# Softmax maxima ahead of the stack reads in the DMA queue, and the slots of the projections moved

### Which function is being tuned?

```python
x = layernorm(x + attn(x, x, x, ..., causal=True), ln1)
x = layernorm(x + attn(x, ctx, ctx, ..., causal=False), ln2)
rw = softmax(x @ router_w + router_b); top 2 of 8, softmax of those two
x = layernorm(x + sum_of_two_experts(gelu(x @ w1 + b1) @ w2 + b2), ln3)

def attn(q_in, k_in, v_in, ...):
    Q, Kp, V = projections with bias, 16 heads of 16
    scores = einsum("bqhd,bkhd->bhqk", Q, Kp) / sqrt(16)
    return softmax(scores) @ V @ wo + bo
```

### What was edited?

- SyncE places the second half's maxima first in a cycle, then reads the stacks of item c+2; before, it read those of c+3 at the end of the cycle.
- Both rows of a half (partitions 48 and 112) are written by one transfer.
- The second half is turned in slot 0 (before: slot 1) and negated in slot 0. The projections move: q in slots 0 and 1, k in 1 and 2, v in 2 and 3.
- The logits are computed in slot 4 in bank misc[2] and copied by ScalarE in slot 5; VectorE did it before in slot 2, with the bias added. The bias is now added once for all, ahead of the router's softmax. ScalarE's copy of v moves from slot 5 to 4.

```diff
@@ sync
             def place_maxima(it, half):
                 eng.wait_ge(act_m, 2 * it + half + 1)
-                for c in range(2):
-                    at = TILE * c + ROWS
-                    eng.dma_start(q_stack[it % NSTK][at:at + 1, 4 * half:4 * half + 4, :].bitcast(F32),
-                                  m_neg[half][it % 2][4 * c:4 * c + 4, :].bitcast(F32)).then_inc(m_placed[half][it % 2], 16)
+                eng.dma_start(q_stack[it % NSTK][ROWS:P:TILE, 4 * half:4 * half + 4, :].bitcast(F32),
+                              m_neg[half][it % 2][:, :].bitcast(F32)).then_inc(m_placed[half][it % 2], 16)
...
-                load, proj, smax, now = c + 5, c + 3, c + 1, c
+                load, proj, stacks, smax, now = c + 5, c + 3, c + 2, c + 1, c
                 if there(now):
                     place_maxima(now, 1)
+                if there(stacks):
+                    eng.wait_ge(bounced[stacks % 2], 64 * (stacks // 2 + 1))
+                    wait(eng, pe_t, NPAIR * (stacks - NSTK + 1))
+                    read_stack(stacks, 0, q_stack, ((0, 0, 2), (2 * HD, 0, 1)))
+                    read_stack(stacks, 1, k_stack, ((0, 0, 1), (HD, 0, 2)))
                 if there(load) and load > 0:
                     load_x(load)
...
                 if there(smax):
                     place_maxima(smax, 0)
-                if there(proj):
-                    eng.wait_ge(bounced[proj % 2], 64 * (proj // 2 + 1))
-                    wait(eng, pe_t, NPAIR * (proj - NSTK + 1))
-                    read_stack(proj, 0, q_stack, ((0, 0, 2), (2 * HD, 0, 1)))
-                    read_stack(proj, 1, k_stack, ((0, 0, 1), (HD, 0, 2)))
@@ scalar
-                    if p == 1 and there(now):
-                        minus_max(now, 1)
+                        if there(now):            # slot 0
+                            minus_max(now, 1)
...
+                    if p == 4 and there(proj):
+                        ...                       # v_aug <- misc[0], was in slot 5
                     if p == 5:
                         if there(smax):
                             minus_max(smax, 0)
+                        if there(norm - 1) and is_cross(norm - 1):
+                            it = norm - 1 - B
+                            eng.wait_ge(pe_lg, it + 1)
+                            a.activation(tables.lg[:, it * ST:(it + 1) * ST, :].rearrange("p t e -> p (t e)"),
+                                         misc[2][:, S:S + ST * E], ACT.Copy).then_inc(act_lg, 1)
@@ vector
-                    if p == 2 and there(norm - 1) and is_cross(norm - 1):
-                        ...                       # lg <- misc[0] + rb_row
@@ tensor
                     if p == 0:
                         if there(fin):
                             values(fin, G - 1)
+                        if there(now):
+                            wait(eng, dve_ct, done_cross(proj))
+                            wait(eng, act_v, done(proj - 1))
+                            max_rows(now, 1)
                         if there(proj):
                             ...
                             project(proj, "q", 2, 0, pe_q)
-                    if p == 1: logits (misc[0]); max_rows(now, 1); project q 1
-                    if p == 2: project k 0, k 1
-                    if p == 3: values(now, 0); project_values(proj, 0)
-                    if p == 4: project_values(proj, 1); values(now, 1); max_rows(smax, 0)
+                    if p == 1: project q 1, k 0
+                    if p == 2: project k 1; project_values(proj, 0)
+                    if p == 3: values(now, 0); project_values(proj, 1)
+                    if p == 4: values(now, 1); logits (misc[2]); max_rows(smax, 0)
                     if p == 5: ...
                             wait(eng, act_m, min(2 * done(now) + 1, 2 * ITEMS))
+                            wait(eng, act_lg, done_cross(norm - 1))
                             ...
                             output(fin, 0)
```

More of the change, by code:

```diff
@@ L111, in attention_program @@
         rw_sb = sb("rw_sb", [P, DC, E])
-        rb_row = sb("rb_row", [P, E])
         ident = tables.ident
@@ L193, in attention_program @@
         pool_res, pool_eps, pool_rstd, pool_z = sem("pool_res"), sem("pool_eps"), sem("pool_rstd"), sem("pool_z")
-        pe_x2t, pe_lg, act_x2t, dve_lg = sem("pe_x2t"), sem("pe_lg"), sem("act_x2t"), sem("dve_lg")
+        pe_x2t, pe_lg, act_x2t, act_lg = sem("pe_x2t"), sem("pe_lg"), sem("act_x2t"), sem("act_lg")
         tables_chain = sem("tables_chain")
@@ L272, in _ @@
             eng.dma_start(rw_sb[:, :, :], router[0].rearrange("(c p) e -> p c e", p=P)).then_inc(ld_rows, 16)
-            eng.dma_start(rb_row[:, :], router[1].partition_broadcast(P)).then_inc(ld_rows, 16)
+            eng.dma_start(tables.rb_row[:, :], router[1].partition_broadcast(P)).then_inc(ld_rows, 16)
             for c in CYCLES:
-                load, proj, smax, now = c + 5, c + 3, c + 1, c
+                load, proj, stacks, smax, now = c + 5, c + 3, c + 2, c + 1, c
                 if there(now):
                     place_maxima(now, 1)
+                if there(stacks):
[3 more added lines that the diff above has]
+                    read_stack(stacks, 1, k_stack, ((0, 0, 1), (HD, 0, 2)))
                 if there(load) and load > 0:
@@ L447, in minus_max @@
                 eng.wait_ge(pe_mt, 2 * it + half + 1)
-                wait(eng, m_placed[half][it % 2], 32 * (it // 2))
+                wait(eng, m_placed[half][it % 2], 16 * (it // 2))
                 bk = misc[0] if half else misc[2]
@@ L495, in _ @@
                         high_part(proj, "k", 1, pe_k, act_k)
+                    if p == 4 and there(proj):
+                        eng.wait_ge(v_ones, NSTK)
+                        eng.wait_ge(pe_v, done(proj))
+                        wait(eng, pe_av, G * (proj - NSTK + 1))
+                        a.activation(v_aug[proj % NSTK][:, :, :, 0:HD].rearrange("p t h d -> p (t h) d"),
+                                     misc[0][:, :].rearrange("p (k d) -> p k d", d=HD), ACT.Copy).then_inc(act_v, 1)
                     if p == 5:
@@ L705, in weights @@
                 if p % 4 == 0:
-                    eng.wait_ge(m_placed[p // 4][it % 2], 32 * (it // 2 + 1))
+                    eng.wait_ge(m_placed[p // 4][it % 2], 16 * (it // 2 + 1))
                 wait(eng, act_exp, NPAIR * it + p)
@@ L818, in _ @@
                             project(proj, "q", 2, 0, pe_q)
-                    if p == 1:
+                    if p == 1 and there(proj):
+                        project(proj, "q", 2, 1, pe_q)
+                        if proj in (0, B):
+                            eng.wait_ge(w_split, 2 if proj == 0 else 8)
                         wait(eng, dve_ct, done_cross(proj))
-                        wait(eng, act_v, done(proj - 1))
+                        wait(eng, act_x2t, done_cross(norm - 1))
+                        project(proj, "k", 1, 0, pe_k)
+                    if p == 2 and there(proj):
+                        project(proj, "k", 1, 1, pe_k)
+                        if proj == 0:
+                            eng.wait_ge(w_split, 3)
+                        wait(eng, act_m, 2 * done(now))
+                        wait(eng, act_v, done(proj - 1))
+                        if c == -2:
+                            eng.wait_ge(row_made, 2)
+                        project_values(proj, 0)
+                    if p == 3:
+                        if there(now):
+                            values(now, 0)
+                        if there(proj):
+                            project_values(proj, 1)
+                    if p == 4:
+                        if there(now):
+                            values(now, 1)
+                        wait(eng, dve_q, done(proj))
+                        wait(eng, dve_y, done(fin - 1))
                         if there(norm - 1) and is_cross(norm - 1):
@@ L825, in _ @@
                             for t in range(ST):
-                                dst = misc[0][:, S + t * E:S + (t + 1) * E]
+                                dst = misc[2][:, S + t * E:S + (t + 1) * E]
                                 for i in range(DC):
@@ L830, in _ @@
                             last.then_inc(pe_lg, 1)
[L831 to L858, removed]
                         if there(smax):
-                            wait(eng, dve_q, done(proj))
-                            wait(eng, dve_y, done(fin - 1))
                             max_rows(smax, 0)
@@ L903, in __init__ @@
         self.lg = sb("lg", [P, NT, E])
+        self.rb_row = sb("rb_row", [P, E])
         self.ident = sb("ident", [P, P])
@@ L1101, in _ @@
             wide = [P, NT, E]
+            then(v.tensor_tensor(lg[:, :, :], lg[:, :, :], tables.rb_row[:, :].unsqueeze(1).to_broadcast(wide), ALU.add))
             then(v.tensor_reduce(mx[:, :], lg[:, :, :], axis=AX.X, op=ALU.max))
```

### Where does the old version spend its time?

How to read it: one execution, slowest core, us unless ns; L and a number is a source line. 1 busy time by engine, 2 the same in 40 slices (tenths; PEclk the granted TensorE clock), 3 DMA queues, 4 the chain that set the end, 5 groups by cost and what they waited for, 6 DMA issues and landing times. The chain is left out here.

```text
span 1371.7 us, 32449 instructions
## 1 busy us (share of the span) xinstructions
PE 1167.9 (85%) x11271; PEld 987.9 (72%) x11271; DVE 993.3 (72%) x1764; ACT 842.3 (61%) x1660; POOL 619.4 (45%) x865
## 2 busy tenths in 40 slices
PE   4498998889989899899987227999999999999965
PEld 3376776767766666666654126999999999999933
DVE  1356776867768788888874396888888888788636
ACT  2144454444546565565554026999999999899735
POOL 3003535445353444535435353555555554454348
PEclk9679999999999999999988557999999999999978
DMA  5886877868778787787730038677677777677265
GB/s 121 169 155 133 162 143 147 161 141 170 151 157 165 167 160 161 160 163 165 136 78 17 18 123 278 226 231 227 228 233 238 241 237 238 209 231 228 88 201 183
DMA packets 170372, 234.50 MB, mean 171 GB/s; under 512 B 20640, under 2 KB 130720, under 8 KB 170272
## 3 DMA queue, kind: packets, MB, share of 16 engines
q1 hardware_dynamic: 159136, 204.29, 60.6%
q0 software_dynamic: 10048, 28.85, 6.4%
q10 hardware_dynamic: 1088, 0.00, 0.0%
HBM read 175.98 MB, written 56.39 MB: 169 GB/s over the span
## 5 line engine op out<-in xcount | busy, mean ns | idle before, releaser
L442 ACT ACTIVATE probs<-t_bank 128x768 f32<-128x768 f32 (+1 forms) x256 | 235.1, 918 | 322.5 <-PE t_bank L723 190.6
L1410 DVE TENSOR_TENSOR wl<-w_raw,wh 128x512 fp32r<-128x512 f32 x312 | 215.2, 691 | 23.7 <-ACT wh L1376 2.7
L542 DVE TENSOR_REDUCE maxima<-s_bank 128x6 f32<-128x768 f32 x128 | 122.1, 954 | 113.1 <-PE s_bank L696 112.0
L1376 ACT ACTIVATE wh<-w_raw 128x512 fp32r<-128x512 f32 x312 | 198.9, 639 | 6.6 <-PEq L971 6.6
L538 DVE TENSOR_REDUCE maxima<-s_bank 128x4 f32<-128x1024 f32 x128 | 156.3, 1221 | 57.1 <-PE s_bank L686 55.5
L387 POOL TENSOR_TENSOR ot_lo<-ot,ot_hi 128x256 fp32r<-128x256 f32 x64 | 45.5, 732 | 330.3 <-ACT ot_hi L493 330.3
L1452 PE MATMUL h_bank<-xh,wh 128*128 128x256 f32 x624 | 180.6, 289 | 1.5 <-DVE xl L1414 1.5
L1452 PE MATMUL h_bank<-xl,wh 128*128 128x256 f32 x624 | 177.3, 284 | 0.0
L1452 PE MATMUL h_bank<-xh,wl 128*128 128x256 f32 x624 | 176.8, 283 | 0.0
L1404 DVE TENSOR_TENSOR hl<-h,hh 128x256 fp32r<-128x256 f32 x312 | 132.9, 426 | 60.4 <-ACT h L1366 55.2
L1434 PE MATMUL y_bank<-wh,hl 128*128 128x256 f32 x624 | 175.9, 282 | 0.0
(11 more groups left out here) (269 smaller groups left out, 2898.3 us busy)
## 6 DMA issues: line engine op xcount, KB each, us to landing
w_raw<-in_L_xattn_e_w_dram SPq DMA_DIRECT2D x78, 1024.0 KB, 5.4
q_stack<-qk_bounce SPq DMA_DIRECT2D x64, 256.0 KB, 4.5
k_stack<-qk_bounce SPq DMA_DIRECT2D x64, 256.0 KB, 7.2
qk_bounce<-q_hi SPq DMA_DIRECT2D x32, 256.0 KB
qk_bounce<-q_lo SPq DMA_DIRECT2D x32, 256.0 KB
qk_bounce<-k_hi SPq DMA_DIRECT2D x32, 256.0 KB
qk_bounce<-k_lo SPq DMA_DIRECT2D x32, 256.0 KB
q_stack<-qk_bounce SPq DMA_DIRECT2D x64, 128.0 KB, 5.0
```

What stands on the lines that cost most here:

```text
L442: a.activation(probs[g % 2][:, 2 * (p % 2):2 * (p % 2) + 2].rearrange("p h a s -> p h (a s)")[:, :, 0:cols], t_bank[:, :].rearrange("p (h ...
L542: v.tensor_reduce(maxima3[s][:, :, half, :, i].rearrange("p q c -> p c q"), s_bank[:, :].rearrange("p (c n) -> p c n", c=2)[:, :, 0:3 * P] ...
L1376: a.activation(piece(wh[near.parity], j), piece(w_raw[near.parity], j), ACT.Copy).then_inc(act_w, 1)
L1410: v.tensor_tensor(piece(wl[near.parity], j), piece(w_raw[near.parity], j), piece(wh[near.parity], j).bitcast(F32), ALU.subtract).then_inc( ...
```

### How fast was the old version?

| what | value |
|---|---|
| median of 3 runs | 1375.23 us (1370.65 to 1376.49) |
| profiled execution | 1373.69 us |
| its span | 1371.7 us |
| mean granted TensorE clock | 0.925 |
| busy: TensorE, VectorE, ScalarE, GpSimd | 85%, 72%, 61%, 45% |
| queue of SyncE and ScalarE (q1), share of 16 DMA engines | 60.6% |

### What was expected?

TensorE was taken as the engine the others wait for in the attention cycles. Of 46 us of waits 33 go, minus 5 for the logits' copy, plus 5 for the clock: 33 us off 1375, so 1342 us, range 1318 to 1370.

### Did it help?

Run time went up by 2.9%.

The kernel after the change took 1413.62 us (median, 1406.38 to 1419.77, 4 runs), the one before 1374.34 us beside it (1370.65 to 1376.49, 4 runs): a ratio of 1.0287, 95% interval 1.0239 to 1.0335. It is slower by 2.9%. Ratios compare fast runs alone, while each time is the median of all runs; this matters only with the stack reads put back, where four of ten runs were slow (1378.32 to 1381.13 us) and the six fast ones have a median of 1369.5 us.

What follows compares the result with a forecast made beforehand.

Steps and rivals of the forecast that it cites:

- The wait that was to go: TensorE idling in the attention cycles for late negated maxima, 46.4 us in all; the wait at slot 4 should go in most cycles.
- of which I take 33 as gone for good: Of 46 us of TensorE's waits for the maxima, 33 us were to vanish, with some coming back at slot 0.
- The way to the other side: DMA queue full at the first half's maxima, slot 0 waits 2 us in 32 cycles: 1393 us; chance of slower 0.10.
- 5 us back for a self stretch at 1.00: Some 5 us gained in the self-attention cycles, whose granted clock is 0.95 where the denser cross stretch has 1.00.
- The logits' copy: Copy moves from VectorE to ScalarE; slot 5 output products wait some 0.3 us in 16 cycles, a cost of 5 us.

### Why was the prediction wrong?

**The main cause.** The change made the kernel slower (1413.62 against 1374.34 us) because it put the stack reads (the reads of a later item's projections from DRAM) behind the second half's maxima in SyncE's program. With those reads alone put back ahead of them, and all the rest of the change kept, the kernel took 1371.11 us, ratio 0.9982 (0.9939 to 1.0026) to the one before. A cycle has eight slots; the product of slot 0 needs the first four pairs' maxima of its item (the first half), that of slot 4 the second half. SyncE issues in program order. ScalarE makes the second half's maxima in slot 0 of a cycle, after slot 0's product, and this product needs the first half's maxima. So the reads can't be issued before the first half has landed, and they, the loads and the bounce writes then run in one block of 19 us, at whose end the next first half waits its turn. The kernel before issued the reads 3.9 us after the first half's transfer (322.78 to 326.71), while the maxima were on their way; the one after does it 12.2 us later (330.77 to 342.94), with the DMA engines at 0.01 to 0.02 busy for the last 4.8 us of that. Averaged over the attention, the cycle grew from 21.3 to 22.5 us.

Before, SyncE's first read of the stacks, TensorE's slot 0 product, and ScalarE's copy of the second half:

```profile
326.71 2.54 SPq L258 DMA_DIRECT2D q_stack<-qk_bounce  x4
```

```profile
327.14 0.39 PE L717 MATMUL t_bank<-q_stack,k_stack 49*128 49x256 f32 x2
```

```profile
331.10 0.36 ACT L450 ACTIVATE m_neg<-misc 8x256 fp32r<-8x256 f32 x1
```

**The wait that was to go did go.** The prediction took TensorE's 46.4 us of waiting for the maxima as what could be won, and put it mostly in slot 4, behind the stacks. Slot 4 held 38.9 us of it before and holds none after. That reading of the trace was right.

**The step that failed** was "of which I take 33 as gone for good": the prediction expected only some of the wait to return at slot 0, because it counted bytes ahead of the first half's maxima in the queue, and did not ask what the moved reads would wait for. All of it returned and 20.0 us more: 26 waits in slot 0, 66.4 us, 2.6 us each. The trace of before had what was needed: the reads were issued at 326.71, ahead of the slot 0 product at 327.14, and ScalarE's copy of the second half ended only at 331.46. The change makes that copy a slot earlier, but still behind the slot 0 product; by the least distance seen after (3.1 us) the reads could start at about 330.2, 3.5 us later than they did (an estimate), in a cycle of 21 us of which the DMA engines already worked 0.79, and any wait in slot 0 is added to it in full.

**The way to the other side** was named: 2 us of wait in each of 32 cycles, 64 us against 46, for 1393 us, at 1 chance in 10. Its place and size of waits (64, measured 66.4) are what happened. Its reason is only half of it: it named a queue that is full when the first half comes, and not that the reads fill it late because they wait for slot 0; over 270 to 340 us the DMA engines' share in fact fell, from 0.79 to 0.69. It came out 20 us short since it left the clock alone.

**The clock went the other way.** The prediction gave 5 us back for a self stretch at 1.00. After slot 0 waits of 3.88 and 3.40 us TensorE ran at a granted 0.50 for 4.8 us, where 16 products of the values took 1.51 us instead of 0.86. In the 3 us behind each of the 25 waits after the first, the granted clock was between 0.50 and 0.74 after 16 of them (waits of 1.65 to 3.88 us) and 1.00 after nine (0.72 to 2.00 us). Over 270 to 340 us it was 0.87 (before: 0.95). The Trainium skill, TensorE: Matmul & The Clock Gate, Part 1, says that the clock is gated by how busy the engine has been of late, at half or at full rate; the trace agrees, with 1.2 GHz after the wait that ended at 338.30 and 2.4 GHz from 346 to 352. The same 11271 matmuls were busy 20.9 us longer, half of the whole loss. Not all of this is the waits': at the end of the attention, where no wait for the maxima stands, TensorE was busy for 21.9 us at 0.69 where it was 17.5 us at 0.92 before. With the maxima's waits nearly gone (first half on ScalarE's queue, 18.9 us left) the clock over 270 to 340 us was 1.00 and TensorE was busy 7.9 us less than before. So the prediction's return of the clock was right for a kernel whose waits go, and not for this one.

**The logits' copy** was taken as 5 us (an estimate of 0.3 us in 16 cycles). The copy takes 0.16 us on ScalarE, and TensorE's waits for ScalarE's maxima ahead of the output product went from 12.4 to 13.3 us. The term was too large, and it doesn't matter.

**Is it the place in the queue?** The kernel after, with the first half's maxima alone sent by ScalarE on its own queue, took 1341.62 us, ratio 0.9783 (0.9711 to 0.9855) to before; waits fell from 66.4 to 18.9 us, though the reads were still issued behind the second half's maxima. The Trainium skill, DMA: Bandwidth & Descriptors, Queues, rings and completion order, says that a DMA engine takes one queue's descriptors in order and goes round between the queues that have work. The traces fit both halves: on the shared queue the slot 0 product came 8.2 us after ScalarE's copy began (330.10 to 338.30), on its own queue 5.8 us (311.74 to 317.49), not at once. The loss therefore needs both links, the reads held back and the maxima behind them in one queue. Cutting either one removes it (1371.11 and 1341.62 us).

**The other parts of the change** (maxima turned in slot 0, one transfer a half, projections and logits in other slots) add nothing in sum where the reads are ahead: 1371.11 us against 1370.21. That is two effects, as the profiled executions show: from the first item's maxima to the last item's it took 658.7 us where it took 664.6 before, and the end of the attention behind them took 30.1 us, at a clock of 0.57, where it took 20.5 us at 0.92. Why the clock is lower there was not tried. Behind the moved reads these parts carry much: with the reads moved alone the kernel took 1539.11 us, and with the whole change but two transfers a half in place of one 1446.55 us. From the slot 0 product to the next reads these two take 8.2 and 4.8 us on average, the kernel after 3.9, and on a closed loop each microsecond counts in every cycle: 4.5 and 1.3 us more a cycle make the 126 and 33 us within a few us. Of the single transfer's gain, the issue that it saves ahead of the reads is 0.6 to 0.7 us a cycle.

### What carries over to other kernels?

Before moving a transfer in an engine's issue order, ask what the instruction in front of it waits for: a large transfer behind a small one that waits for compute inherits that wait, and can close a loop through the queue (here 2.9%, and 12.3% with the reads moved alone). A small transfer that the critical engine waits for may belong on a queue of its own: here that was 72 us better than the same order on one queue, while placing the second half's maxima ahead of the reads on the shared queue lost 39 us. When sizing a wait of TensorE, look at the granted clock after it too: busy time grew here as much as the waits did.

### What did the runs show of the hardware?

- A transfer of 8 KB, issued behind other transfers on one queue, had TensorE start 7.5 us after its issue (330.77 to 338.30); on the other hardware queue 5.4 us (312.12 to 317.49), with the first queue's transfers still under way.
- Two transfers of one row each in place of one of two rows cost 33 us in a program of 32 cycles (1446.55 against 1413.62 us), more than the 0.6 us of a second issue explains by itself.
- After waits of 3.40 and 3.88 us TensorE was granted 0.50 of its clock for the next 4.8 us; one wait of 1.65 us had the same behind it for 4.2 us, and one of 2.00 us left the clock at 1.00 for the next 3 us.
